# Loading and multiplying the input and the first value/gate weights ahead of the context in a fused decoder layer

### What is the reference?

```python
qkv = (x @ w_qkv).reshape(b, t, 3, 16, 64)
q, k, v = qkv[:, :, 0], qkv[:, :, 1], qkv[:, :, 2]
gate = sigmoid((x @ w_gate).reshape(b, t, 16, 64))
q, k = elu(q) + 1.0, elu(k) + 1.0
k_cum = cumsum(k, axis=1)
kv = cumsum(k[..., None, :] * v[..., :, None], axis=1)
out = einsum('bthj,bthij->bthi', q, kv) / (einsum('bthj,bthj->bth', q, k_cum)[..., None] + 1e-06)
x = layernorm(x + (out * gate).reshape(b, t, 1024) @ w_out)
kh, vh = split_heads(ctx @ W_k + b_k), split_heads(ctx @ W_v + b_v)
attn = softmax(einsum('bhqd,bhkd->bhqk', split_heads(x @ W_q + b_q), kh) / 4.0)
x = layernorm(x + merge_heads(attn @ vh) @ W_o + b_o)
x = layernorm(x + real(ifft(fft(x) @ w_freq)) + bias)
```

### Which lines change?

The input and the first value/gate weights become two pieces each, one for each half of the contraction, and they are loaded, split and multiplied first, with four token tiles accumulating in four PSUM banks at once. The first query/key weights follow, then the context with its key and value weights. ScalarE takes the splits of the later pieces between the evacuations of the four tiles. The value bias row has a semaphore of its own; the other two bias rows are loaded by GpSimd once the second query/key weights have been split, ahead of the key parts in GpSimd's order.

```diff
-        CTX0, KEY, CTX1, VALUE, XT, VG0, QK0, VG1, QK1, VG2, VG3, OUT0, QK2, QK3, OUT1, QO = range(16)
+        XT0, VG00, XT1, VG01, QK0, CTX0, KEY, CTX1, VALUE, VG1, QK1, VG2, VG3, OUT0, QK2, QK3, OUT1, QO = range(18)
+        VG0 = (VG00, VG01)
...
-            XT: (ta_hi[:], ta_lo[:], k_tiles(raw[:, 4096:5120]), x_turned),
-            VG0: (wvg_hi[:, :, 0], wvg_lo[:, :, 0], k_tiles(raw[:, 1024:2048]), w_vg[0]),
+            XT0: (ta_hi[:, 0], ta_lo[:, 0], raw[:, 4096:4608], x_turned[:, 0]),
+            XT1: (ta_hi[:, 1], ta_lo[:, 1], raw[:, 4608:5120], x_turned[:, 1]),
+            VG00: (wvg_hi[:, 0, 0], wvg_lo[:, 0, 0], raw[:, 1024:1536], w_vg[0][:, 0]),
+            VG01: (wvg_hi[:, 1, 0], wvg_lo[:, 1, 0], raw[:, 1536:2048], w_vg[0][:, 1]),
...
+        FIRST_VALUES = [T0, T1, S0, S1]
...
-            for n in (CTX0, KEY, CTX1, VALUE, XT, VG0, QK0, VG1, QK1):
+            for n in range(XT0, VG2):
                 load(n)
...
-            pool.dma_start(bv_rows[:], b_v.partition_broadcast(P)).then_inc(rows_landed, 16)
+            pool.dma_start(bv_rows[:], b_v.partition_broadcast(P)).then_inc(value_bias_landed, 16)
+            pool.wait_ge(w_lo_done, QK1 + 1)
             pool.dma_start(bo_rows[:], b_o.partition_broadcast(P)).then_inc(rows_landed, 16)
             pool.dma_start(fb_row[:], f_bias.unsqueeze(0)).then_inc(rows_landed, 16)
...
+            for bank in FIRST_VALUES:
+                claim(bank)
+            for c in range(NC):
+                pe.wait_ge(w_lo_done, VG0[c] + 1)
+                for t, bank in enumerate(FIRST_VALUES):
+                    last = three(ps[bank][:], [h[:, c, t * P:(t + 1) * P] for h in ta],
+                                 [wvg_hi[:, c, 0, :], wvg_lo[:, c, 0, :]], c == 0, c == NC - 1)
+                    if c == NC - 1:
+                        last.then_inc(full_act[bank], 1)
+            pe.wait_ge(w_lo_done, QK0 + 1)
+            for side in range(2):
+                project_qk(0, side)
             for bank in SB:
                 claim(bank)
             for c, split in ((0, KEY), (1, CTX1)):
...
-            pe.wait_ge(w_lo_done, VG0 + 1)
-            for n, (g, t) in enumerate(EARLY):
-                if n == FIRST_PAIR_AT:
-                    pe.wait_ge(w_lo_done, QK0 + 1)
-                    for side in range(2):
-                        project_qk(0, side)
-                    pe.wait_ge(w_lo_done, VG1 + 1)
-                values_gate(g, t, TB)
+            pe.wait_ge(w_lo_done, VG1 + 1)
+            for t in range(2):
+                values_gate(1, t, TB)
...
-            for n in range(CTX0, QK0):
+            for n in range(XT0, QK0):
                 split(n)
...
+            act.wait_ge(filled, 6)
+            values_gate(0, 0, FIRST_VALUES)
+            split(QK0)
+            values_gate(0, 1, FIRST_VALUES)
+            split(CTX0)
+            values_gate(0, 2, FIRST_VALUES)
+            split(KEY)
+            values_gate(0, 3, FIRST_VALUES)
+            split(CTX1)
+            split(VALUE)
+            act.wait_ge(w_lo_done, XT1 + 1)
+            for side in range(2):
+                elu(side)
+            split(VG1)
             act.wait_ge(cols_landed, 16)
-            first_of_keys(0)
+            for m in range(2):
+                first_of_keys(m)
             act.activation(bqs_col[:], bq_col, ACT.Copy, scale=QUERY_SCALE)
...
+            split(QK1)
+            for t in range(2):
+                values_gate(1, t, TB)
...
-            for n in range(CTX0, BELOW_PAIRS):
+            for n in range(XT0, VG2):
                 split(n)
-            split(VG1)
-            split(QK1)
             dve.wait_ge(filled, 2)
-            dve.wait_ge(rows_landed, 48)
+            dve.wait_ge(value_bias_landed, 16)
```

More of the change, by code:

```diff
@@ L147, in decoder_kernel @@
         rows_landed = sem("rows_landed")
+        value_bias_landed = sem("value_bias_landed")
         four_landed = sem("four_landed")
@@ L180, in decoder_kernel @@
         }
-        BELOW_PAIRS = QK0 + 1
         SPLIT_IN = {0: (VG2, VG3), 1: (OUT0, QK2), 2: (QK3,), 3: (OUT1,), 4: (QO,)}
         raw_landed = [sem(f"raw_landed_{n}") for n in pieces]
-        EARLY = [(0, t) for t in range(NT)] + [(1, t) for t in range(2)]
-        FIRST_PAIR_AT = 4
         def values_in(p):
@@ L298, in _ @@
                 pool.sem_inc(q_part_ready[1], 1)
-            pool.wait_ge(rows_landed, 48)
+            pool.wait_ge(rows_landed, 32)
             pool.wait_ge(residual_free, 1)
@@ L482, in _ @@
                 for g, t in values_in(p)[:1]:
-                    pe.wait_ge(w_lo_done, (VG0, VG1, VG2, VG3)[g] + 1)
+                    pe.wait_ge(w_lo_done, (VG01, VG1, VG2, VG3)[g] + 1)
                     values_gate(g, t, PJ)
@@ L605, in mix @@
                         add_turned(OUT_SUMS[u], i, (mix_hi, mix_lo), u, c)
-            pe.wait_ge(rows_landed, 48)
+            pe.wait_ge(rows_landed, 32)
             pe.wait_ge(filled, 7)
@@ L674, in values_gate @@
             def values_gate(g, t, banks):
-                bank = banks[t % 2]
+                bank = banks[t % len(banks)]
                 full(bank)
@@ L692, in first_of_keys @@
                 act.drain().then_inc(evacuated[bank], 1)
+            act.wait_ge(filled, 6)
[12 more added lines that the diff above has]
+            split(VG1)
             act.wait_ge(cols_landed, 16)
-            first_of_keys(0)
+            for m in range(2):
+                first_of_keys(m)
             act.activation(bqs_col[:], bq_col, ACT.Copy, scale=QUERY_SCALE)
[L696 to L702, removed]
-                    split(VG1)
-                if n == FIRST_PAIR_AT:
-                    act.wait_ge(w_lo_done, BELOW_PAIRS)
-                    split(QK1)
-                    for side in range(2):
-                        elu(side)
-                values_gate(g, t, TB)
+            split(QK1)
+            for t in range(2):
+                values_gate(1, t, TB)
             for p in range(PAIRS):
```

### What does the profiler show before the change?

The page is one execution under the profiler, slowest core; times in us unless marked ns, Lnnn a source line. Parts: engine busy times, 40 slices in busy tenths (PEclk is TensorE's granted clock), DMA queues, the critical chain, the costliest instruction groups (busy, mean ns, idle before and its releaser), DMA issues.

```text
span 223.9 us, 3764 instructions; the slowest of 8 cores (219.3 to 223.9 us)
## 1 busy us (share of the span) xinstructions
PE 200.4 (90%) x1436; PEld 142.0 (63%) x1436; DVE 146.8 (66%) x349; ACT 110.7 (49%) x220; POOL 27.3 (12%) x28
## 2 busy tenths in 40 slices
PE   0859999999999999999999984989999999999960
PEld 0657779797987879798988963224444444645750
DVE  0530957897958585677845553997888898362384
ACT  3445946555424542525023267005767767597333
POOL 8306400000001910000000006600000000000000
PEclk9997999999999999999999999555999999999997
DMA  5989360000410996034000004112100000000002
GB/s 119 291 201 344 146 189 3 0 4 0 84 12 0 131 123 123 0 84 153 4 0 0 0 2 107 34 36 72 38 0 0 4 5 4 1 3 0 0 0 94
DMA packets 8769, 13.51 MB, mean 60 GB/s; under 512 B 1200, under 2 KB 6000, under 8 KB 8752
## 3 DMA queue, kind: packets, MB, share of 16 engines
q1 hardware_dynamic: 8480, 13.01, 23.2%
q0 software_dynamic: 128, 0.26, 1.3%
q10 hardware_dynamic: 144, 0.00, 0.0%
HBM read 9.57 MB, written 0.52 MB: 45 GB/s over the span
## 4 chain that ended last, share of the span: by engine, by line
PE 71%; DVE 13%; DMA 6%; ACT 4%; SPq 2%; issue 2%; ACTq 0%; DVEq 0%
PE ps_PJ L319 18%; PE ps_OA L572 8%; PE ps_T L561 5%; DMA arena<-in_w_vg 5%; PE ps_S L537 4%; PE ps_S L392 4%; DVE rowmax L960 4%; PE ps_T L319 3%; PE ps_OB L426 3%; PE ps_OA L426 3%; PE ps_PJ L459 2%; PE ps_PJ L561 2%; PE ps_S L319 2%; DVE state L840 2%; PE ps_PJ L537 2%
## 5 line engine op out<-in xcount | busy, mean ns | idle before, releaser
L960 DVE TENSOR_REDUCE rowmax<-ps_S 128x1 f32<-128x512 f32 x43 | 28.2, 685 | 6.7 <-PE ps_S L537 6.1
L781 ACT ACTIVATE arena<-ps_T 128x512 f32<-128x512 f32 x43 | 24.8, 595 | 10.1 <-PE ps_T L561 10.0
L537 PE MATMUL ps_S<-keys_area,arena 96*128 96x512 bf16 x43 | 19.7, 466 | 3.5 <-DMA arena<-arena 2.7
L572 PE MATMUL ps_OA<-arena,v 128*32 128x256 f32 x256 | 20.9, 399 | 0.2 <-ACT arena L774 0.2
L561 PE MATMUL ps_T<-arena,keys_area 98*128 98x256 bf16 x86 | 17.0, 287 | 0.0
L672 ACT ACTIVATE arena<-ps_PJ 128x512 f32<-128x512 f32 x16 | 9.6, 598 | 13.7 <-PE ps_PJ L319 13.6
L960 DVE TENSOR_REDUCE rowmax<-ps_PJ 128x1 f32<-128x512 f32 x21 | 14.4, 685 | 1.4 <-PE ps_PJ L537 0.8
L319 PE MATMUL ps_PJ<-ta_hi,wqk_hi 128*128 128x512 f32 x32 | 14.1, 440 | 0.4 <-DVE wqk_lo L824 0.4
L781 ACT ACTIVATE arena<-ps_PJ 128x512 f32<-128x512 f32 x21 | 12.5, 596 | 3.5 <-PE ps_PJ L561 3.5
L829 DVE SCALAR_TENSOR_TENSOR arena<-arena 128x512 f32<-128x512 f32 x16 | 11.0, 691 | 3.9 <-ACT arena L673 3.6
L561 PEld LDWEIGHTS ps_T<-arena,keys_area 98*128 98x128 bf16 x86 | 7.7, 102 | 8.0 <-issue 6.2
(11 more groups left out here) (230 smaller groups left out, 497.4 us busy)
## 6 DMA issues: line engine op xcount, KB each, us to landing
keys_area<-arena SPq DMA_DIRECT2D x12, 128.0 KB, 5.9
arena<-arena SPq DMA_DIRECT2D x24, 64.0 KB, 2.6
keys_area<-in_w_vg SPq DMA_DIRECT2D x2, 512.0 KB, 14.6
keys_area<-in_w_qk SPq DMA_DIRECT2D x2, 512.0 KB, 14.9
arena<-in_w_out SPq DMA_DIRECT2D x2, 512.0 KB, 6.0
arena<-in_dft SPq DMA_DIRECT2D x1, 768.0 KB, 6.6
xw<-in_ctx_turned SPq DMA_DIRECT2D x2, 256.0 KB, 4.9
arena<-in_w_kv SPq DMA_DIRECT2D x2, 256.0 KB, 5.1
```

What stands on the lines that cost most here:

```text
L537: pe.matmul(ps[bank][:], qs[0:STACK, h, t * P:(t + 1) * P], ks[0:STACK, h, :], start=True, stop=True).then_inc(full_dve[bank], 1)
L572: last = pe.matmul(ps[OA][32 * j:32 * j + 32, 0:HALF], v2[:, kt, 4 * (grp % 4) + j, :], probs[:, n % 2, j, :], start=(kt == 0), stop=(kt = ...
L781: act.activation(probs[:, n % 2, 2 * jj:2 * jj + 2, :], ps[bank][:].rearrange("p (h t) -> p h t", h=2), ACT.Exp).then_inc(evacuated[bank], 1)
L960: dve.tensor_reduce(dst, ps[bank][:], X, ALU.max).then_inc(evacuated[bank], 1)
```

### What were the times without the change?

| what | value |
|---|---|
| time, median of 2 runs | 226.61 us (225.06 to 228.17) |
| time of the profiled execution | 225.71 us |
| its span, slowest core (core 3); all cores | 223.9 us; 219.3 to 223.9 us |
| TensorE busy | 200.4 us (90%) |
| VectorE busy | 146.8 us (66%) |
| ScalarE busy | 110.7 us (49%) |
| GpSimd busy | 27.3 us (12%) |
| the chain that ended last | PE 71%, DVE 13%, DMA 6%, ACT 4% |
| in it, the load of the first value/gate weights | 5% |
| one 128x512 ELU evacuation on ScalarE (L672) | 598 ns |
| one 128x256 value evacuation on ScalarE (L677) | 385 ns |

### Faster or slower?

Change in run time: +1.6%.

The kernel became slower. Its median is 231.21 us against 227.77 us for the kernel before, and the ratio is 1.0165 with a 95% interval of 1.0113 to 1.0218. In the profiled executions the time is 230.71 us against 225.71, and the span of the slowest core 228.9 us against 223.9.

The account below looks back on a forecast made before the run. The first pair was taken to be bounded by VectorE's tail as well as TensorE, so it would start about 2 us earlier, not 4. 225.7 minus 2 us gave 224.0 us, range 221.5 to 226.8.

Parts of the forecast that it names:

- VectorE's tail: Before the first pair: second query/key split (1.21 us), value bias adds (0.74 twice), ELU (1.28); forecast to end near 27.9 us.
- The idle 2.4 us: TensorE's wait for the first value/gate weights, 13.90 to 16.30 us, which was to leave TensorE in the new order.
- may slow VectorE's tail by some tenths: Ahead of the first pair: GpSimd's key parts, moved behind the late bias rows, slow VectorE by some tenths of a us.
- first value tile at about 11.4 us: ScalarE takes its first finished value tile then, with an estimated 11.6 us of work before the second query/key split.
- second query/key split at about 23.0: ScalarE's half of that split comes at about 23.0 us instead of 24.61, so the first pair starts about 2 us earlier.
- Later pairs keep their pace: Behind the first pair's start: pace is unchanged, so the gain of 2 us should last to the end.
- the slow clock that leaves with the old idle stretch: TensorE's first value/gate products, at granted clock 0.53 after the idle wait: about 1.7 us of slow clock leave.
- another way: Strongest alternative: GpSimd's late start and late context splits stretch VectorE's tail, later loads miss their pairs; 228 us, no separate chance.

### Why was the prediction wrong?

The prediction was 224.0 us in a range of 221.5 to 226.8, with a gain of 2 us carried to the end. The measured median is 231.21 us, a loss of 3.4 us by the medians, and of 1.65% by the ratio.

**The main cause.** In the new order the first head pair waits for VectorE's first ELU, which stands in VectorE's queue behind the second query/key split, whose half on ScalarE starts at 24.76 us instead of 22.48, and is stretched from 1.28 to 2.94 us by GpSimd's key parts running beside it. Both were shown by runs with one edit each. With GpSimd held until the ELU was over, the ELU took 1.28 us and the kernel 228.57 us (1.0085 times before, 1.0042 to 1.0128). With VectorE's half of that split put behind the ELU, the ELU ended at 27.11 us on the median core instead of 31.25, and the kernel took 225.60 us (0.9965, 0.9907 to 1.0023), which is no loss any more. The second edit took the key parts off the first ELU too, so what the queue cost beside the collision is the difference between the two runs, some 2.7 us.

**Right: what bounds the stretch.** The forecast said that the first pair waits not for TensorE alone but for VectorE's tail, from the second query/key split to the ELU. It did: TensorE stood 2.83 us waiting for the ELU on the profiled core. The idle 2.4 us ahead of the first value/gate weights did leave, and ScalarE's work between its first value tile and the split was 11.0 us where 11.6 were forecast.

**Wrong: GpSimd "may slow VectorE's tail by some tenths".** This is the step with the worst size. It was 1.66 us on the tail, all of it in the ELU, and more through the clock. In the old order, with only the late bias rows and late key parts added, the ELU took 2.96 us and the kernel 230.16 us (1.0147, 1.0040 to 1.0253). The trace of before gave a warning: a GpSimd subtraction of 1.16 us took 2.04 us where it ran beside a VectorE split, which took 1.94 us instead of 1.23:

```profile
23.07 2.04 POOL L287 TENSOR_TENSOR arena<-arena 128x512 bf16<-128x512 f32 x1
24.25 1.94 DVE L824 TENSOR_TENSOR wvg_lo<-keys_area,wvg_hi 128x1024 fp32r<-128x1024 f32 x1 [0.18 <-ACT wvg_hi L669]
```

The Trainium skill, page "SBUF — State Buffer", section "Who interferes with whom", says that a VectorE instruction with two SBUF inputs contends with a GpSimd instruction that reads SBUF, and that one with at most one SBUF input does not, outside the two-port modes. The traces agree: the ELU and the split, each with two SBUF inputs, were stretched (2.94 instead of 1.28 us, 1.57 instead of 1.23), while the mask (1.29 us for two) and the bias adds (0.74 us), which read PSUM and one SBUF operand, were not.

**Wrong: the first value tile at about 11.4 us, and so the second query/key split at about 23.0.** These were the forecast's starts on ScalarE. On the median core ScalarE took the tile at 13.77 us and started the split at 24.76. TensorE was forecast to start at about 6.7 us on pieces of the same size as the old first ones; it started at 8.28, because the first half of the weights landed later: ScalarE took the second piece at 6.87 us against 5.25. From TensorE's start to the tile it took 5.25 to 6.50 us, where the forecast's two times leave 4.7; the first products ran at the slow pace for longer on some cores, on core 0 from 9.53 to about 14.4 us, against 2.7 us on the profiled core of the kernel before. On core 3, where the second piece was taken at 4.72 us, the tile came at 12.03 and the split at 23.03, as forecast. Even there the second pair started at 38.86 us against 37.68 on that core before, so the lateness of the split isn't the whole loss.

**Wrong: the base.** The gain was counted from the start of the second query/key split on ScalarE in the kernel before, 24.61 us. That belonged to the slowest core of the profile. Over the eight cores the median was 22.48 us. Even the forecast 23.0 would have been a loss for the typical core. The 225.7 us that 2 us were taken from was one execution, too; the median of ten was 227.77. The new order takes work that ScalarE did while it waited for the first value/gate weights (the context splits and the first key evacuation) and puts it behind the first value tile.

**Wrong: the pace of the first pair.** "Later pairs keep their pace" held from the second pair on. But TensorE now idled 3.0 us before the first pair, and on the profiled core the next 4.3 us ran at a mean granted clock of 0.67; the first pair took 9.01 us to the second on the median core instead of 7.46. The forecast counted the slow clock that leaves with the old idle stretch, and not the one that a new idle stretch brings.

The prediction also named another way, by which GpSimd's late start and the late context splits stretch VectorE's tail and later loads miss their pairs, at 228 us. GpSimd's part in it was true; the price was too low. The context splits did their harm in ScalarE's queue and not by stretching the tail, of which all but the ELU kept its length, and the later pairs kept their pace. This way had no chance of its own in the forecast.

**Open.** Even with the ELU ahead, the first pair starts at 27.85 us on the median core, only 0.24 us earlier than in the kernel before. There TensorE goes into the first pair without a wait, and its first product comes at 8.06 us instead of 6.69. That this late start is what holds the pair now is argued and was not tried. Why the first half of the weights lands later than the old second piece of the same size was not tried.

### What carries over to other kernels?

Here an ELU whose inputs were written at 22.86 us ran at 30.13, since it stood behind a split that its stage didn't need: look, for each engine, at what stands ahead of the instruction that releases the next stage, and when that becomes ready. When work is moved on GpSimd, look at which VectorE instructions with two SBUF operands it will run beside. Count a gain from the median core, as the slowest changes from execution to execution (in the kernel before it was core 3 in the profiled one, and cores 2, 6 and 7 in others), and count the idle stretch that a reordering makes as well as the one that it takes away.

### What was unexpected in the hardware?

The same idle time of TensorE had two outcomes. With GpSimd held, every core but one idled 1.94 to 1.98 us before the first pair; on six cores, the one that idled 2.48 us among them, the next stretch ran at the full clock, and on two it ran at about 0.62 and the pair took 1.6 us longer.

In the collision both engines lost time, and so did an instruction that was in progress first. Of the two ELU instructions of the kernel after, the first began at 30.13 us, 0.2 us ahead of GpSimd's first subtraction by the profile, and still took 1.93 us, against a mean of 0.68 where the ELU ran alone. That subtraction kept its 1.17 us; GpSimd's cast behind it took 0.96 us instead of 0.61, and its second subtraction 1.48 instead of 1.16. VectorE's groups between 30.1 and 30.5 us in that execution (busy us, mean ns, idle before):

```profile
L843 DVE SCALAR_TENSOR_TENSOR arena<-arena 128x512 f32<-128x512 f32 x1 | 1.9, 1928 | 0.0
```

The Trainium skill, page "SBUF — State Buffer", section "Who interferes with whom", says that issue order and not the shape of the operation decides which engine is blocked, and for VectorE's two-port modes that the engine that issues first has the shared ports for the whole instruction. By these spans the instruction that came first was the one held up, and the measured lengths decide here; but spans of GpSimd are rough, and no run shows in which mode the ELU ran.

In the first loads the cores moved less between 4 and 6 us in the new order, 59 to 188 GB/s against 153 to 323 GB/s in the kernel before, read from the stretch of each core; on core 1 alone the two were alike (188 and 189). That fits the later landing of the second piece; its cause stays open.
